# Reordering an attention and top-2 expert kernel: loads, norm factors, bias sums, the drain and the gathers

## The edit

It reorders work on all engines and adds a few tables; the arithmetic of the result is the same.
1. **Start.** ACT issues `bk` ahead of `Wk`. The factors come in two groups, eight tiles on DVE (after the statistics of eight tiles) and three on POOL.
2. **Bias sums in pieces.** `gather_bias(0)` and `(1)` are spread over tiles 3 to 8; `q_rest(0)` moves to tile 7.
3. **`bv` between matrices.** POOL does `add_bv` between matrices 2 and 3. ACT takes `w1_hi(1, 1)` ahead, `matrix_hi(3)` behind `keep_product(3)`, `sum_hi(3)` into turn 1; DVE takes `w1_rest(1, 1)` ahead.
4. **Drain.** `gather_bias(15)` leaves the last turn: two pieces behind `choose(9)`, two behind the clears' table (`ends_done`), ahead of the splits of matrix 15. On ACT, `sum_hi(15)` moves behind `xn2T_part(10)`; on POOL, `sum_lo(15)` behind the scatters. SP clears ends first, loads the first three blocks' rows itself, and loads expert 2's weights after them. `multiply(13, 0)` is cut in halves around a transpose. The first G waits for one product copy less (30, not 32).
5. **Gates.** `gate_weights` goes ahead of `tables_done`, out of the expert loop; ACT splits expert 2's weights one step later.
6. **Gathers by tile.** A small matmul counts per tile the rows of the last two experts (`late_hot`), eight DVE operations turn the counts into the number of blocks that each tile needs (`needs`), and POOL waits before each gather for that number. DVE adds k=0 after step 29 of the expert loop (ahead of its last step), k=1 at the end.

The diff, cut to its core:

```diff
@@ start: factors, POOL, ACT, DVE
+    FACTORS = [(0, 2 * PER), (2 * PER, TILES - 2 * PER)]
...
-            t0, n = GROUPS[g]
+            t0, n = FACTORS[g]
...
-            for g in range(1, len(GROUPS)):
-                finish_factors(pool.wait_ge, G, g, pool)
+            finish_factors(pool.wait_ge, G, 1, pool)
...
-            for j in (1, 2, 3):
+            for j in (1, 2):
                 matrix_lo(j)
                 sum_lo(j)
             pool.wait_ge(small_in, n_small[0])
             for t in range(TILES):
                 add_bv(t)
+            matrix_lo(3)
+            sum_lo(3)
...
                 act.dma_start(wv_raw[:, :, :], Wv.rearrange("(k p) d -> p k d", p=P)).then_inc(wv_in, 16)
+                act.dma_start(wk_raw[:, :, D], bk.rearrange("(k p) -> p k", p=P)).then_inc(wqk_in, 16)
                 act.dma_start(wk_raw[:, :, 0:D], Wk.rearrange("(k p) d -> p k d", p=P)).then_inc(wqk_in, 16)
                 act.dma_start(wq_raw[:, :, :], Wq.rearrange("(k p) d -> p k d", p=P)).then_inc(wqk_in, 16)
-                act.dma_start(wk_raw[:, :, D], bk.rearrange("(k p) -> p k", p=P)).then_inc(wqk_in, 16)
...
             w1_hi(1, 0, SPARE)
+            w1_hi(1, 1, MISC)
             sum_hi(2)
+            keep_product(3)
             keep_bias_row(1, MIX)
             matrix_hi(3)
-            keep_product(3)
-            w1_hi(1, 1, MISC)
-            sum_hi(3)
...
             statistics(0)
+            statistics(1)
             rough_factors(0)
...
                 if t == 3:
-                    gather_bias(0)
-                    q_rest(0)
+                    gather_bias(0, (0, 1))
+                if t in (4, 5):
+                    gather_bias(0, (t - 2,))
@@ drain: SP
             load_weights(1)
+            load_down(1)
             store_bias_row(TILES + 2)
             store_product(2 * TILES + 4)
-            load_down(1)
             store_product(2 * TILES + 5)
-            load_weights(2)
-            load_down(2)
+
+            sp.wait_ge(ends_done, 1)
+            clear_ends(0, padded[0])
+            clear_ends(E // 2, padded[1])
             load_bias(0)
             store_bias_row(TILES + 3)
             store_product(2 * TILES + 6)
-            sp.wait_ge(ends_done, 1)
-            clear_ends(0, padded[0])
-            clear_ends(E // 2, padded[1])
+            store_product(2 * TILES + 7)
+            sp.wait_ge(padded[0], 16 * (E // 2))
+            sp.wait_ge(rows_done, 1)
+            sp.wait_ge(scattered, 16 * TOPK * TILES)
+            for i in range(3):
+                row = sp.value_load(at(block_row[0:1, :], i), min_val=0, max_val=E * REGION - P)
+                sp.dma_start(xblk[:, i, :], xs[bass.ds(row, P), :]).then_inc(rows_in[i], 16)
+            load_weights(2)
+            load_down(2)
@@ drain: DVE
-                if s == TILES:
-                    gather_bias(MATS - 1)
                 add_mix(s - 1)
...
-            dve.wait_ge(m_hi, MATS)
-            dve.wait_ge(m_lo, KH * (MATS - 1))
-            last_rest((0, 1))
+            gather_bias(MATS - 1, (0, 1))
             place_tile(TILES - 2)
             choose(TILES - 1)
+            V.tensor_tensor(late_hot[:, :, :], hot_all[:, :, 0, E - 2:E], hot_all[:, :, 1, E - 2:E], ALU.add
+                            ).then_inc(chosen_done, 1)
             place_tile(TILES - 1)
...
             V.tensor_tensor(table8[:, 0, :], tokens, region_base[:, :], ALU.add).then_inc(ends_done, 1)
+            gather_bias(MATS - 1, (2, 3))
+            dve.wait_ge(m_hi, MATS)
+            dve.wait_ge(m_lo, KH * (MATS - 1))
+            last_rest((0, 1))
@@ tables, gates, gathers
+            for k in range(TOPK):
+                table(V.tensor_scalar(needs[:, k, :], block_count[:, k, :], upto[:, E - 3 + k:E - 2 + k], None, ALU.add))
...
+            gate_weights()
+            dve.sem_inc(tables_done)
...
-                if s == 1:
-                    gate_weights()
+                if s == BLOCKS:
+
+                    add_picked(0)
...
             for k in range(TOPK):
-                done = pool.value_load(table8[0:1, 1, k:k + 1], min_val=1, max_val=BLOCKS)
-                pool.wait_ge(y_out, 16 * done)
-                pool.sem_inc(pool_passed)
                 for t in range(TILES):
                     n = width(t)
+                    done = pool.value_load(needs[0:1, k, t:t + 1], min_val=1, max_val=BLOCKS)
+                    pool.wait_ge(y_out, 16 * done)
+                    pool.sem_inc(pool_passed)
                     pool.indirect_dma_start(
```

More of the change, by code:

```diff
@@ L168, in attention_then_top2_experts @@
         up_to = keep.place("up_to", [P, E, E])
+        tiles_to = keep.place("tiles_to", [P, TILES, TILES])
+        late_hot = keep.place("late_hot", [P, TILES, TOPK], BF16)
+        needs = keep.place("needs", [P, TOPK, TILES], I32)
         table8 = keep.place("table8", [P, 2, E], I32)
@@ L635, in _ @@
             scatter(TILES - 1)
+            sum_lo(MATS - 1)
             def product_lo(e):
@@ L732, in x_rows @@
                 w = width(t)
-                g = [i for i, (t0, n) in enumerate(GROUPS) if t0 <= t < t0 + n][0]
-                act.wait_ge(factors_done, g + 1)
+                act.wait_ge(factors_done, 1 if t < 2 * PER else 2)
                 nc.scalar.activation(xn2_all[:w, t, :], x1[:w, t, :], ACT.Identity,
@@ L842, in tiles @@
                 pT_part(s - 1, 1)
+                if s == 1:
+                    sum_hi(3)
                 keep_bias_row(j, MIX)
@@ L875, in _ @@
             keep_bias_row(LATE, MIX)
-            sum_hi(MATS - 1)
             xn2_copy(TILES - 1)
@@ L879, in _ @@
             xn2T_part(TILES - 1)
+            sum_hi(MATS - 1)
             keep_product(2 * LATE)
@@ L947, in _, with product @@
         def _(pe):
-            def product(o, pairs, inc=None):
+            def product(o, pairs, begins=True, ends=True):
                 m = [(a[i], b[j]) for a, b in pairs for i, j in PASSES]
                 for n, (a, b) in enumerate(m):
-                    last = nc.tensor.matmul(o, a, b, start=n == 0, stop=n == len(m) - 1)
+                    last = nc.tensor.matmul(o, a, b, start=begins and n == 0, stop=ends and n == len(m) - 1)
                 return last
@@ L1007, in sum_bias, with multiply @@
                                  ).then_inc(bias_mm, 1)
-            def multiply(j, d):
+            def multiply(j, d, chunks=range(KH)):
                 pe.wait_ge(m_lo, KH * (j + 1))
@@ L1012, in multiply @@
                 e = j // 2
-                product(ps[:, bank_of(2 * j + d), :],
-                        [(both(w1T[e % 2], slice(None), k, slice(d * P, (d + 1) * P)),
-                          (hi[j % HIS][:, k, :], lo[j % RAWS][:, k, :])) for k in range(KH)]).then_inc(prod_mm, 1)
+                last = product(ps[:, bank_of(2 * j + d), :],
+                               [(both(w1T[e % 2], slice(None), k, slice(d * P, (d + 1) * P)),
+                                 (hi[j % HIS][:, k, :], lo[j % RAWS][:, k, :])) for k in chunks],
+                               begins=0 in chunks, ends=KH - 1 in chunks)
+                if KH - 1 in chunks:
+                    last.then_inc(prod_mm, 1)
             def value_rows(t):
@@ L1121, in rank @@
                 last = t == TILES - 1
+                if last:
+                    pe.wait_ge(chosen_done, TILES + 1)
+                    nc.tensor.matmul(ps[:, bank, 352:352 + TILES * TOPK], ones[:, :],
+                                     late_hot[:, :, :].rearrange("p t k -> p (t k)"), start=True, stop=True)
                 nc.tensor.matmul(ps[:n, bank, 288:288 + E], tri[:n, :n], chosen[:n, t % 2, :], start=True, stop=False)
@@ L1205, in _ @@
             route(TILES - 2)
+            multiply(LATE, 0, range(KH // 2))
             turn_xn2(TILES - 1)
-            multiply(LATE, 0)
+            multiply(LATE, 0, range(KH // 2, KH))
             rank(TILES - 2)
@@ L1377, in _ @@
             V.tensor_tensor(bqk_each[:, :], bqk[:, 0, :], wk_raw[:, :, D], ALU.mult).then_inc(bqk_mult, 1)
-            statistics(1)
-            rough_factors(1)
             dve.wait_ge(wvT_hi, 2)
@@ L1609, in _ @@
             table(V.tensor_copy(table8[:, 1, SLOTS:E], upto[:, 0:E - SLOTS]))
-            table(V.tensor_copy(table8[:, 1, 0:1], upto[:, E - 2:E - 1]))
             table(sub(ends, upto, nblk))
@@ L1629, in gate_weights, with add_picked @@
                     table(V.tensor_reduce(gates[:, k, :], gate_h[:, :, :], AX_X, ALU.add))
+            gate_weights()
+            dve.sem_inc(tables_done)
+            def add_picked(k):
+                for t in range(TILES):
+                    n = width(t)
+                    dve.wait_ge(gathered[t][k], 16)
+                    if k > 0:
+                        dve.wait_ge(part_added, t + 1)
+                    V.scalar_tensor_tensor(x1[:n, t, :], picked[:n, t, k, :], gates[:n, k, t:t + 1],
```

(14 more changed lines are left out.)

53 lines of the change are left out of this document (34 added, 19 removed).

## The program it belongs to

```python
h = layernorm(x)
q, k, v = h @ Wq.T + bq, h @ Wk.T + bk, h @ Wv.T + bv
x = x + softmax(q @ k.T / 16 + 2 * adj) @ v
h = layernorm(x)
scores = h @ router_w + router_b            # 8 experts, top 2 of the softmax are the gates
u = h @ w1[e] + b1[e]                       # 256 -> 512
y = (silu(u @ wg[e] + bg[e]) * (u @ wv[e] + bv[e])) @ w2[e] + b2[e]   # 512 -> 512 -> 256
out = x + sum over the two experts of gate * y
```

## Baseline

| | us |
|---|---|
| median of three executions | 471.55 |
| the profiled execution, its own time | 470.31 |
| span of the profiled execution, first to last instruction | 468.6 |
| PE busy | 395.0 (84% of the span) |
| DVE busy | 315.5 (67%) |
| POOL busy | 253.6 (54%) |
| ACT busy | 186.7 (40%) |
| mean granted TensorE clock | 0.936 of full speed |

### One profiled run, no edit

The page is one execution under the profiler, slowest core; times in us unless marked ns, Lnnn a source line. Parts: engine busy times, 40 slices in busy tenths (PEclk is TensorE's granted clock), DMA queues, the critical chain, the costliest instruction groups (busy, mean ns, idle before and its releaser), DMA issues.

```text
span 468.6 us, 8074 instructions
## 1 busy us (share of the span) xinstructions
PE 395.0 (84%) x2271; PEld 338.9 (72%) x2271; DVE 315.5 (67%) x744; ACT 186.7 (40%) x332; POOL 253.6 (54%) x283
## 2 busy tenths in 40 slices
PE   1779979969999999999994928599888899999810
PEld 1668858858899889988883716488777788888710
DVE  4685768268789888988878712766556567776662
ACT  2475654425554554555344513322223233333200
POOL 2354639873396568557765570743875730006482
PEclk9989979979999999999997978979999999999965
DMA  8661554536656674774496793316663621114353
GB/s 260 224 225 46 196 177 164 168 105 195 200 161 198 192 239 151 225 229 122 151 321 185 220 326 131 101 47 226 246 226 124 234 94 59 56 58 124 87 155 93
DMA packets 44861, 78.94 MB, mean 168 GB/s; under 512 B 5278, under 2 KB 25186, under 8 KB 43796
## 3 DMA queue, kind: packets, MB, share of 16 engines
q1 hardware_dynamic: 32484, 64.48, 41.7%
q10 hardware_dynamic: 9712, 8.39, 5.7%
q0 software_dynamic: 2624, 5.56, 4.0%
HBM read 56.13 MB, written 22.29 MB: 167 GB/s over the span
## 4 chain that ended last, share of the span: by engine, by line
PE 57%; DMA 14%; POOL 10%; DVE 7%; issue 5%; ACT 3%; ACTq 2%; DVEq 2%; SPq 1%; POOLq 0%
PE ps L951 25%; PE ps L1243 16%; DMA expert_out<-ysum 7%; PE ps L1141 5%; POOL lo L581 3%; POOL picked L673 3%; PE ps L1143 2%; PE ps L1094 2%; DVE acc L1353 2%; DMA wk_raw<-in_L_gnn_bk 2%; DMA first_row<-in_L_ffn_bv 2%; POOL x L578 2%; PE ps L1275 1%; DMA expert_rows<-zeros 1%; PE ps L999 1%
## 5 line engine op out<-in xcount | busy, mean ns | idle before, releaser
L581 POOL TENSOR_TENSOR lo<-raw,hi 128x512 fp32r<-128x512 f32 x60 | 77.6, 1325 | 64.9 <-DVE acc L1353 60.4
L1243 PE MATMUL ps<-weights,bT_hi 128*128 x232 | 73.8, 400 | 0.0
L951 PE MATMUL ps<-hi,w1T_lo 128*128 128x512 f32 x128 | 56.2, 439 | 5.1 <-DVE w1T_lo L1294 4.5
L1243 PE MATMUL ps<-weights,bT_lo 128*128 x116 | 49.9, 430 | 9.0 <-issue 4.8
L673 POOL DMA_INDIRECT picked<-expert_out,ypos_i x22 | 26.1, 1186 | 55.5 <-DMA expert_out<-ysum 49.4
L951 PE MATMUL ps<-lo,w1T_hi 128*128 128x512 f32 x128 | 53.2, 416 | 0.0
L951 PE MATMUL ps<-hi,w1T_hi 128*128 128x512 f32 x128 | 53.2, 415 | 0.0
L1243 PEld LDWEIGHTS ps<-weights,bT_hi 128*128 128x128 f32 x232 | 44.9, 193 | 7.7
L1141 PE MATMUL ps<-v,pT_hi 128*128 128x256 f32 (+3 forms) x242 | 44.9, 287 | 2.9 <-DVE pT_lo L1294 2.9
L1243 PE MATMUL ps<-weights,gT_hi 128*128 x232 | 42.6, 282 | 0.0
L1353 DVE SCALAR_TENSOR_TENSOR acc<-raw,b1T,acc 128x512 f32<-128x512 f32 x48 | 40.7, 849 | 1.7
(11 more groups left out here) (212 smaller groups left out, 972.2 us busy)
## 6 DMA issues: line engine op xcount, KB each, us to landing
raw<-in_L_ffn_wg SPq DMA_DIRECT2D x8, 1024.0 KB, 6.3
raw<-in_L_ffn_wv SPq DMA_DIRECT2D x8, 1024.0 KB, 6.8
products<-ring SPq DMA_DIRECT2D x28, 256.0 KB, 4.1
landed<-products SPq DMA_DIRECT2D x7, 1024.0 KB, 7.4
adj_sb<-in_adj SPq DMA_DIRECT2D x10, 677.0 KB
bias<-biases SPq DMA_DIRECT2D x8, 640.0 KB, 5.2
w1raw<-in_L_ffn_w SPq DMA_DIRECT2D x8, 512.0 KB, 4.9
landed<-in_L_ffn_w SPq DMA_DIRECT2D x8, 512.0 KB, 4.1
```

What stands on the lines that cost most here:

```text
L581: G.tensor_tensor(lo[j % RAWS][:, k, :], raw[j % RAWS][:, k, :], r32(hi[j % HIS][:, k, :]), ALU.subtract).then_inc(m_lo, 1)
L951: last = nc.tensor.matmul(o, a, b, start=n == 0, stop=n == len(m) - 1)
L1243: last = nc.tensor.matmul(o, stationary[i][:, k, :], part(e, ats[j] + k * width, width), start=n == 0, stop=n == len(m) - 1)
```

## Expected

PE was taken to bound the dense stretches, with gains only in its stalls elsewhere. 0.2 + 9.5 + 13.7 + 10 = 33.4 us off the profiled 470.31 gave 436.9, as a median 438 us; range 429 to 450.

## Measured

The kernel now needs 4.2% less time.

The change takes 451.78 us (median of four executions, 449.79 to 452.88) for 471.2 us before, a ratio of 0.958 (95% interval 0.953 to 0.963). It is faster, but by 19.4 us where 33.4 were forecast, and it lies just above the range of 429 to 450. The profiled execution took 451.26 us, its span is 449.5.

The account below looks back on a forecast made before the run.

Parts of the forecast that it names:

- Start: Up to the first turn of the tile loop: 0.2 us won, from -1 to 2, with 0.3 from loading bk ahead.
- the wait for POOL that was foreseen there: Ahead of the first half product: POOL's last chunk begins about 0.9 us later, so PE waits for POOL.
- Turns 1 and 2: First turns of the tile loop: 9.5 us won, from 2 to 12.5, by removing PE's waits and low clock.
- what it does new: add_bv runs beside matrix 3's accumulations: costs between 0 and 3.6 us, at 0.91 for each of four; 2 taken.
- the sign of being wrong: Turns 1 and 2: accumulations of 1.5 us each beside add_bv would show the forecast wrong.
- The mark named for it: Turns 1 and 2: if right, no wait of PE at 60 to 100 over 2.2 us.
- The rival of DVE and POOL colliding: Turns 1 and 2: eight accumulations beside POOL cost 7.3 us more, giving 445.5 us; chance 0.16.
- Drain and first blocks: Loop's end through first expert blocks: 13.7 us won, from 8 to 17; rows 5.8 sooner, gates' wait and low clock gone.
- what SP queues between clears and rows: Drain: two bias transfers and two product stores, some 1.3 us at 0.35 each, now stand in SP's queue.
- the 0.95 of the first G: First blocks: the first G waits for two product copies less, worth 0.95 us.
- Tail: Last gathers and additions: 10 us won, from 5 to 11.5, by fetching early; 2.0 us a gather with register cost.
- Turns 3 to 10: Tile loop, forecast as turns 3 to 11: nothing won, the same work at the same 16.10 us a turn.

Follow-up runs that it names:

- e1: The changed kernel with bk loaded behind Wq again, nothing else undone: 448.62 us, ratio 0.952.
- e3: The changed kernel with the eleven additions of bv on POOL behind matrix 3 again, as before the change: 444.79 us, ratio 0.945.
- the two repairs together: The changed kernel with bk behind Wq again and the additions of bv spread out over matrices and turns: 435.98 us, ratio 0.927.
- e2: The changed kernel with DVE's small sum behind the logits taking row_add as a scalar column, not a second tensor: 445.12 us, ratio 0.947.
- e9: The changed kernel with the gate weights made inside the loop of blocks again, behind block 1's work on DVE: 458.12 us, ratio 0.969.
- e10: The changed kernel with one wait for each half of the gathers again, in place of one per tile: 458.44 us, ratio 0.974.

## Review

### Why the prediction failed, step by step

**Start.** "The gain lies between 0 and 4.35" had no loss in it, though the prediction knew that the queue is not shortened. `Wq` behind the column came 2.15 us later. The steps behind made up most of it (the half product at 35.60 for 35.48 in the kernel before), but the wait for POOL that was foreseen there, 2.85, brought low clock, which was not counted: 0.73 over the next 5.4 us, some 1.3 us. In the time it cost some 3 us (e1).

**Turns 1 and 2: this step failed.** It bounded the cost of "what it does new" by four accumulations of 0.91 each. These cost less than said: 3.39 us for three beside additions, against 2.33, is 0.35 more each (1.13 in all, where 1.5 was named as the sign of being wrong), and PE waits 2.30 for `pT_lo` behind them, 0.68 without the additions (e3), so 1.6 (taken: 2). Not looked at was what the move puts together: ten splits right behind eleven additions, with no pause in which DVE's next two-tensor operation gets in. That is the 9.70 us on DVE, 7.98 on PE and 2.6 of low clock behind it (5.29 - 2.74). The mark named for it, no wait over 2.2 us between 60 and 100, showed it. What could be won there was sized rightly: 34.14 us in the two repairs together against 44.45 before is 10.3, forecast 9.5, but with `bv` spread out, an order that the step did not price. The rival of DVE and POOL colliding had the engines right, and its 0.16 was too little; its price of 7.3 was again made of accumulations. The Trainium skill, page "SBUF — State Buffer", section "Who interferes with whom", calls the ports that VectorE and GpSimd share an exclusive lock and says that the order of issue decides who is blocked. The gates agree: POOL's split began at 295.58 and took 4.53, DVE's operation began at 295.73 and took 4.50. In turn 1 DVE's sum stood through eight instructions of POOL, seven of which began after it, and there the measurement decides. The same section says that an instruction of VectorE with at most one input in SBUF, outside its two-port modes, doesn't contend; `w1T_lo` of e2, with one tensor in PSUM, agrees, with 0.68 us beside the splits, as does the column form, with 0.21.

**Drain and first blocks: right in size,** 6.4 and 7.3 for 5.8 and 7.9. The sum named 1.3 us for what SP queues between clears and rows and did not subtract it; the clears begin 5.1 sooner, counted from turn 11, and the rows 1.3 sooner behind them, so it cost nothing that shows. Of the 7.3 the gates are all (7.6 in e9); nothing is left for the 0.95 of the first G. **Tail: right in size,** 10.2 for 10, but a gather costs no register time (mostly 1.26 us apart), and none follows the last block; DVE's additions set the end. **Turns 3 to 10: nothing,** as said; the later blocks took 1.3 more (0.2 and 0.3 more in e9 and e10). With turn 1 repaired alone the time is 440.6, with `bk` too 436.0. That this is near the forecast of 438 does not make the step right, since the repairs undo two of the changes that it counted on.

### What to carry to other kernels

Work that fills an idle engine also takes away the pause in which its neighbour got in. Where DVE and POOL share a stage, list DVE's operations with two tensors in SBUF, however small, beside POOL's stretches, and place them where POOL waits. A stall is only cured when the operations behind it on the same engine are followed too: made short, the sum handed its stall to the next one.

### What was not expected of the hardware

A sum of 128x1 on DVE stood 9.70 us, eight operations of POOL long, while the median of its eleven executions in that run is 1.22. A load of one KB in 4-byte elements held up a load of 256 KB behind it by 3.1 us (10.4 from issue to landing for 7.3, and 7.7 in e1 with the order undone).
